# The running sum of the second gate vector made by GpSimd in two operations a step

**Profile.** The page is one execution under the profiler, slowest core; times in us unless marked ns, Lnnn a source line. Parts: engine busy times, 40 slices in busy tenths (PEclk is TensorE's granted clock), DMA queues, the critical chain, the costliest instruction groups (busy, mean ns, idle before and its releaser), DMA issues.

```text
span 2863.3 us, 42497 instructions; the slowest of 8 cores (2833.8 to 2863.3 us)
## 1 busy us (share of the span) xinstructions
PE 2695.8 (94%) x15042; PEld 1309.7 (46%) x15268; DVE 1510.3 (53%) x2414; ACT 774.5 (27%) x1446; POOL 160.5 (6%) x196
## 2 busy tenths in 40 slices
PE   1688999998899999999999999999999999999999
PEld 1344555555544444444444444444444444444444
DVE  3343877777866677777666121116666666610111
ACT  1121767776623333322222000002222222200000
POOL 1013000000000000000000000000000000000000
PEclk9999999999999999999999999999999999999999
DMA  9997445529644786664444857765444444466772
GB/s 168 200 142 103 67 60 76 74 32 135 131 147 125 184 107 84 85 76 47 44 45 45 118 80 96 90 90 68 43 43 43 43 43 44 44 74 74 96 98 71
DMA packets 175581, 246.19 MB, mean 86 GB/s; under 512 B 7056, under 2 KB 138256, under 8 KB 168976
## 3 DMA queue, kind: packets, MB, share of 16 engines
q0 software_dynamic: 142544, 146.91, 48.9%
q1 hardware_dynamic: 32832, 96.54, 10.9%
HBM read 502.52 MB, written 38.80 MB: 189 GB/s over the span
## 4 chain that ended last, share of the span: by engine, by line
PE 84%; DMA 6%; another core or an unknown queue 3%; issue 3%; DVE 3%; ACT 1%; SPq 0%; DVEq 0%; ACTq 0%; POOLq 0%
PE PSf L809 40%; PE PSf L931 22%; PE PSf L703 7%; PE PSf L694 6%; PE PSf L776 2%; PE PSf L791 2%; DMA wb<-wmod 2%; PE PSf L678 2%; PE PSf L754 1%; DMA sah<-wmod 1%; DMA d<-dw 1%; DMA yx<-x1s 1%; PE PSf L669 1%; ACT s_p L1461 1%
## 5 line engine op out<-in xcount | busy, mean ns | idle before, releaser
L931 PE MATMUL PSf<-d,fuse 128*128 128x512 fp8e4 x3072 | 665.3, 380 | 5.5 <-DMA d<-dw 5.5
L931 PEld LDWEIGHTS PSf<-d,fuse 128*128 128x128 bf16 x3072 | 301.0, 98 | 369.5 <-issue 8.2
L809 PE MATMUL PSf<-s_b,tw 128*128 128x512 bf16 x1507 | 362.3, 381 | 2.7 <-DVE tw L1209 1.2
L809 PE MATMUL PSf<-h2b,gu 128*128 128x512 bf16 x1501 | 359.6, 379 | 1.8
L809 PE MATMUL PSf<-h2b,tw 128*128 128x512 bf16 x1507 | 353.5, 380 | 5.7 <-DVE yt L1353 4.1
L1353 DVE TENSOR_TENSOR yt<-PSf,gbr 128x512 f32<-128x512 f32 x64 | 44.2, 691 | 563.5 <-PE PSf L931 514.1
L1517 ACT ACTIVATE sy<-PSf,gsus 128x512 bf16<-128x512 f32 x192 | 131.7, 687 | 427.8 <-PE PSf L809 212.0
L809 PEld LDWEIGHTS PSf<-h2b,tw 128*128 128x128 bf16 x1536 | 150.4, 98 | 186.0 <-issue 5.4
L809 PEld LDWEIGHTS PSf<-s_b,tw 128*128 128x128 bf16 x1536 | 150.7, 98 | 185.0 <-issue 5.7
L809 PEld LDWEIGHTS PSf<-h2b,gu 128*128 128x128 fp8e4 x1536 | 150.4, 98 | 181.5 <-issue 0.6
L703 PE MATMUL PSf<-wos,at 128*128 128x512 bf16 x998 | 227.9, 383 | 4.6 <-DVE wot L1104 3.4
(11 more groups left out here) (112 smaller groups left out, 2544.1 us busy)
## 6 DMA issues: line engine op xcount, KB each, us to landing
wb<-wmod POOLq DMA_DIRECT2D x12, 2048.0 KB, 20.6
gu<-gw POOLq DMA_DIRECT2D x48, 512.0 KB, 8.5
gu<-uw POOLq DMA_DIRECT2D x48, 512.0 KB, 12.9
d<-dw POOLq DMA_DIRECT2D x48, 512.0 KB, 10.6
xs<-x SPq DMA_DIRECT2D x16, 1024.0 KB, 11.5
x1c<-x SPq DMA_DIRECT2D x16, 1024.0 KB, 6.8
x1s<-x1c SPq DMA_DIRECT2D x16, 1024.0 KB, 4.8
yx<-x1s SPq DMA_DIRECT2D x64, 256.0 KB, 5.0
```

The costliest lines, as they stand in the source:

```text
L809: mm = e.matmul(bank(b), w[kc], act[:, kc, :], start=(begin and kc == 0), stop=(end and kc == 7), skip_group_check=True)
L931: mm = e.matmul(bank(tc), fuse[:, m, tc * 128:(tc + 1) * 128], d8[g % 8][:, mi, :], start=(m == 0), stop=(m == NM - 1))
```

**Timings so far.**

| | before |
|---|---|
| median of 3 runs | 2863.43 us |
| profiled execution, time | 2864.86 us |
| profiled execution, span of its slowest core | 2863.3 us |
| spans of the 8 cores | 2833.8 to 2863.3 us |
| TensorE (PE) busy | 2695.8 us, 94% |
| VectorE (DVE) busy | 1510.3 us, 53% |
| ScalarE (ACT) busy | 774.5 us, 27% |
| GpSimd (POOL) busy | 160.5 us, 6% |
| chain that ended last, share of TensorE | 84% |

**Computes.**

```python
mod = (_silu(L0_c) @ L0_wmod).reshape(L0_c.shape[0], 6, 1, -1)
sa, ca, ga, sb, cb, gb = (mod[:, 0], mod[:, 1], mod[:, 2], mod[:, 3], mod[:, 4], mod[:, 5])
ga = (2 * (ga >= 0) - 1) * jnp.maximum(jnp.abs(ga), 0.25)
gb = (2 * (gb >= 0) - 1) * jnp.maximum(jnp.abs(gb), 0.25)
h = _layernorm(x, axis=-1) * (1 + ca) + sa
x = x + ga * _L0_attn_ref(h, L0_attn_Wq, L0_attn_Wk, L0_attn_Wv, L0_attn_Wo)
h = _layernorm(x, axis=-1) * (1 + cb) + sb
x = x + gb * _L0_ffn_ref(h, ...)     # down(silu(gate(h)) * up(h)), weights rounded to fp8
```

**Patch.** The 16 steps of each quarter move from VectorE's program to GpSimd's. A step was one operation, multiply and add; on GpSimd it is a multiply into a new tile `gtmp` and an add of `gtmp` to `gacc`, kept in order by a new semaphore `gb_pr`. GpSimd makes the steps of a pair before it issues the load two pairs further on, so they come about one pair ahead of their old place, and a load of `wmod` tiles is issued one pair earlier. `ds_b` moves by one slot of 2048 bytes to make room.

```diff
-    ds_b = sb("ds_b", [128, 4, 512], F32, O_H + 25 * 2048)
+    gtmp = sb("gtmp", [128, 512], F32, O_H + 28 * 2048)
+    ds_b = sb("ds_b", [128, 4, 512], F32, O_H + 24 * 2048)
...
@@ gpsimd_program
+        def gb_steps(q):
+
+            s, third = divmod(q - GB_FIRST, 3)
+            for kc in range(GB_EACH * third, min(GB_EACH * (third + 1), 16)):
+                if not 0 <= s < 4:
+                    continue
+                i = 16 * s + kc
+                if kc % 8 == 0:
+                    e.wait_ge(d_ws[i // 8 % 2], 16 * (i // 16 + 1))
+                src = ws[:, i // 8 % 2, kc % 8, :]
+                if i > 0:
+                    e.wait_ge(gb_st, i)
+                if kc == 0:
+                    if s > 0:
+                        e.wait_ge(gb_mm, s)
+                    e.tensor_scalar(gacc[:, :], src, csil[:, 0:1], None,
+                                    ALU.mult).then_inc(gb_st, 1)
+                else:
+                    e.tensor_scalar(gtmp[:, :], src, csil[:, kc:kc + 1], None,
+                                    ALU.mult).then_inc(gb_pr, 1)
+                    e.wait_ge(gb_pr, i - s)
+                    e.tensor_tensor(gacc[:, :], gacc[:, :], gtmp[:, :],
+                                    ALU.add).then_inc(gb_st, 1)
...
         for p in range(3, NPAIR):
+            gb_steps(p - 2)
             for h in range(6):
-                if gb_pair(h) + 3 == p:
+                if gb_pair(h) + 2 == p:
                     load_gb(h + 2)
             pair_read(p - 3)
             load_gu(p)
...
@@ vector_program
-                else:
-                    e.wait_ge(gb_st, i)
-                    ins = e.scalar_tensor_tensor(gacc[:, :], src, csil[:, kc:kc + 1],
-                                                 gacc[:, :], ALU.mult, ALU.add)
-                ins.then_inc(gb_st, 1)
...
                 weight_sum(q, 7)
-                if f == 0:
-                    gb_steps(q, 0, 1)
                 if more:
                     weight_sum(q + 1, 0)
-                if f == 0:
-                    gb_steps(q, 1, 3)
                 if more:
                     weight_sum(q + 1, 1)
                     weight_sum(q + 1, 2)
                 plus_p5(q, 0)
-                if f == 0:
-                    gb_steps(q, 3, 4)
...
                     weight_sum(q + 1, 4)
-                if f == 0:
-                    gb_steps(q, 4, 6)
```

More of the change, by code:

```diff
@@ L328, in build @@
     gb_st = sem("gb_st")
+    gb_pr = sem("gb_pr")
     gb_rd = sem("gb_rd")
```

**Forecast.** It took TensorE as the bound, busy 71.63 of 72 us and 72.63 of 73 us in the stretches from 1112 to 1257 us. Terms of -1 and +2 us gave about 2864 us, with a range of 2857 to 2880 us.

**After the run.** Change in run time: +0.61%.

The change makes the kernel slower by a little: a median of 2880.22 us over 7 runs (2876.78 to 2890.66) against 2863.43 us, and a ratio of 1.0061 with a 95% interval of 1.0044 to 1.0078. Ratios, and the ranges given for the experiments, leave out executions in which the cores of one die ran at a lower granted clock and took longer.

What follows compares the result with a forecast made beforehand.

Steps and rivals of the forecast that it cites:

- Taking the steps from VectorE gives nothing back: Where TensorE is full, removing about 46.7 us of VectorE operations returns at most 0.4 us per stretch, under 2 us in all.
- The size of a step: On GpSimd, two operations of about 1.36 us each make a step 2.7 us, and six steps 16 us.
- The rate holds: On GpSimd, six steps fit in a pair's 24.2 us, and 16 steps take 44 us of a quarter's 73 us.
- The load may go out some 10 us late, which that slack holds: Gate and up load after the ones-product wait: needed more than a pair after it can start, so 10 us late is harmless.
- Mutual slowing of VectorE and GpSimd stays off TensorE's path: VectorE's weight sums may wait for SBUF, up to 11 us per pair; put at 0 to 3 us on the end.
- The way to a slower end: Steps of 5 us make 80 us per quarter against 73; TensorE waits 10 us four times; about 2900 us; chance 0.05.

**Why the prediction was right or wrong.**

It said 2864 us, no change, with a range of 2857 to 2880 us. The kernel took 2880.22 us, 0.6% more than before by the ratio. The time lies just outside the range, and a real loss was taken for none.

The main cause of the 17 us is that gate and up loads reach VectorE late, because GpSimd, which issues them, is held by its steps, and the load of `wmod` tiles stands ahead of them in the queue. VectorE then makes the weight sums and `plus_p5` late, and TensorE waits for `plus_p5`. The loss lies between the first and the fourth ones matmul (those that sum `gacc` over the partitions): 222.5 us before on every core, 228.6 to 246.7 us with the change, mean 236.8 us.

- **Taking the steps from VectorE gives nothing back: right.** TensorE was full in this stage. With the gate and up load issued ahead of the steps, VectorE was rid of the 60 operations of 747 ns, no load went out over some 2 us late, and the stretch was 222.5 or 222.6 us, as before.
- **The size of a step: too small.** It was put at 2.7 us from one 2048-element bf16 operation of 5438 ns, with the add at the same price as the multiply. It took 2.13 us for the multiply, 1.45 us for the add and 0.3 us of gaps, 3.9 us. The least of each was 1.56 and 1.26 us; beside VectorE's work they took up to 3.4 and 2.3 us. Six steps took from 1115.2 to 1137.4 us, 22.2 us and not 16 us.
  The Trainium skill, in "GPSIMD Engine Reference", section "Elementwise — side-by-side cycle accounting", has 4497 ns for an fp32 add of 2048 elements, by which an estimate for 512 would be 1.12 us; the shortest add here took 1.26 us.
- **The rate holds: right, but it was not the question.** 16 steps took 64 us, from 1115.2 to 1178.9 us, less than a quarter's 73 us, and GpSimd then waited for the next ones matmul.
- **"The load may go out some 10 us late, which that slack holds": this is the step that failed.** On the slowest core GpSimd began a quarter's steps only at the ones matmul, at 1115.2 us, 5 us before TensorE started the next pair (1120.1 us), so the steps had no lead of a pair. The six steps held the first gate and up load until it was 17.3 us late, and the next six (1138.6 to 1162.1 us) the second, which went out 18.3 us after its pair had ended. And the change puts the 1024 KB of `wmod` tiles right ahead of that second load, which then needed 26 us from issue to landing; the first, with nothing ahead of it, needed 12.7 us. I priced the first delay too low and the second not at all: the diff shows it, and I read it as a load that merely comes a pair earlier. The two make some 45 us. VectorE came to that sum 26.8 us after the pair's end (1144.7 to 1171.5 us), so the slack of "more than a pair" was there, but only for lateness and landing together. VectorE waited 18.3 us, and TensorE, which had about 9.5 us in hand (the difference), waited 8.8 us.
- **Mutual slowing of VectorE and GpSimd stays off TensorE's path: right.** With the change the eight weight sums of a pair took some 1.8 us longer together (means of the four kinds 1290 to 1672 ns, where 1215 to 1225 ns was usual), against the up to 11 us that the prediction allowed. With the same operations on GpSimd but the gate and up load ahead of the steps, weight sums took 1699 and 1822 ns, longer than with the change, and the ratio to the kernel before was 1.0007.
- **The way to a slower end, with loads that come late, four waits of some 10 us and about 2900 us, had the mechanism.** Its condition, a step of 5 us so that a quarter no longer fits, was wrong: a step of 3.9 us is enough once the order in the queue adds its part. There were two waits on each core, 3.7 to 19.8 us together, and not four of 10 us.

Lateness or the order in the queue, one without the other, costs nothing. Lateness taken away, by issuing the gate and up load ahead of the steps: ratio 1.0007. The `wmod` load put behind the gate and up load, with that still some 17 us late: 1.0007. Steps without their adds, which weakens both: 1.0002. The kernel before with only the queue order of the change: 0.9995. Both put into the kernel before by waits, with no arithmetic on GpSimd: 1.0049 (1.0031 to 1.0067) and a mean stretch of 237.7 us, against 236.8 us with the change. In the four kernels without a loss TensorE waits for nothing in the stretch, on any core.

One sum tells these kernels apart: the time from the end of the pair that frees a load's buffer until that load has landed. Over the 8 cores, from 1100 to 1330 us, it was at most 24.0, 24.6, 26.3 and 34.5 us in the four kernels without a loss, and up to 46.5 us with the change and 45.9 us with the waits. As an estimate, VectorE's 26.8 us and the 9.5 us that TensorE had in hand, both from the slowest core with the change, put the limit at some 36 us, between the two groups.

On the slowest core the two waits (8.8 and 11.1 us) and about 4.1 us of slower matmuls behind them make up nearly all of the 24.2 us. The slower matmuls were read on that core only. Two things stay open: why some cores lost 6 us and others 24 us, and why loads right behind the `wmod` load took a median of 23.4 us with the change and 20.8 and 19.0 us in the two kernels without GpSimd arithmetic.

**What to carry to other kernels.**

An engine that issues loads is not free for other work merely because its busy share is 6%: price new work on it by how late the next load goes out and what now stands ahead of it in the queue, and compare the sum of both with the time at which the consumer's in-order program reaches the data. Put the urgent load first, then the work, then the load that can wait; here that order alone turned 1.0061 into 1.0007. A work estimate that only checks the rate (64 of 73 us) misses this.

**What the runs showed of the hardware.**

- On GpSimd a 128x512 multiply by one number per partition, bf16 to fp32, took 1.56 us at the least and a 128x512 fp32 add 1.26 us. Adding one number per partition to a 128x2048 bf16 tile took 5438 ns in the same kernel.
- The second 512 KB load of each gate and up pair landed 12.2 to 15.4 us after GpSimd issued it in the kernel before, and 17.0 to 22.5 us after it when the load of 1024 KB had been put right ahead of the pair and nothing else was changed.
- GpSimd and VectorE hold each other up unevenly. With the adds on GpSimd, VectorE's sums of two tensors in SBUF rose from 1215 to 1226 ns to as much as 1822 ns in the mean. With the multiplies alone they stayed at 1214 to 1245 ns, though these multiplies themselves were held up (mean 1925 ns, at most 3407 ns, where 1562 ns is the least). The Trainium skill, "SBUF — State Buffer", section "SBUF: two separate sides", says that a VectorE operation with two SBUF inputs and a GpSimd operation that reads SBUF lock each other out for the whole instruction, whichever starts first. With the adds both sides are held up, as it says (an add took up to 2352 ns where 1259 ns is the least); with the multiplies alone the trace shows the hold-up on GpSimd's side only, and the measurement decides.
- After a wait of 8.8 us TensorE's first 8 matmuls took 3.57 us instead of 1.89 us. The granted clock was 0.50 from 1194.0 to 1197.4 us, the lower level of 1.2 GHz, 0.61 from there to 1200.2 us, and 1.00, 2.4 GHz, with the third product, whose 8 matmuls took 1.89 us.
